# A gated recurrence of 1,024 steps: the bias moves from the sigmoid to identity passes, and the number of filler passes a step changes

## What was changed

The bias is split into three bf16 parts on GpSimd and added to the input products by three identity passes a chunk, in one step of four; the sigmoid has no bias tensor any more. The fillers become twelve a step, five in a step that adds the bias. The warm-up passes go from 40 to 85, the first block's input products begin with the parts of the weights that are ready first, and the last store of 16 steps is split into 15 and 1. One constant of the placing of VectorE's pads goes from 31 to 29.

```diff
-    WARM_UP = 40
+    WARM_UP = 85
...
-    REFILL, EDGE, BEFORE, DVE_STEP, LATE, MOST = 128, 63, 31, 18, (4, 5, 6, 7, 8), 6
+    REFILL, EDGE, BEFORE, DVE_STEP, LATE, MOST = 128, 63, 29, 18, (4, 5, 6, 7, 8), 6
...
-                    sp.wait_ge(summed_y, t_blk + 2 * BLK)
-                    sp.dma_start(y[:, x_steps(t_blk)]..., ybuf[:, parity]).then_inc(stored_y[parity], 16)
+                    ends = (BLK - 1, BLK) if last and parity else (BLK,)
+                    for first, end in zip((0,) + ends, ends):
+                        sp.wait_ge(summed_y, t_blk + BLK + end)
+                        sp.dma_start(y[:, (t_blk + first) * COLS:(t_blk + end) * COLS]...,
+                                     ybuf[:, parity, first:end]).then_inc(stored_y[parity], 16)
...
-            pool.memset(warm[:], 1.0).then_inc(warm_ready, 1)
+            pool.memset(ident[:], 0.0).then_inc(zeroed, 1)
...
+            pool.affine_select(out=ident[:], in_=ident[:], compare_op=ALU.not_equal, fill=1.0, base=0,
+                               pattern=[[-1, P]], channel_multiplier=1).then_inc(ident_ready, 1)
             pool.wait_ge(loaded_c, 48)
+            pool.tensor_tensor(bias_s[:, 1], bias_s[:, 0], upper(bias_s[:, 0]), ALU.subtract).then_inc(bias_rest, 1)
+            pool.wait_ge(bias_rest, 1)
+            pool.tensor_tensor(bias_s[:, 2], bias_s[:, 1], upper(bias_s[:, 1]), ALU.subtract).then_inc(bias_split, 1)
...
+            def add_bias(parity, j):
+                for a in range(PARTS):
+                    pe.matmul(bank[parity][j][:, 0:SET], ident[:], upper(bias_s[:, a, j:j + 1]).broadcast_to([P, SET]),
+                              start=False, stop=False, skip_group_check=True)
...
-            pe.wait_ge(x_split, BLK)
+            pe.wait_ge(x0_split, 1)
             for j in chunks:
-                pe.wait_ge(w_split["z"], j + 1)
-                for k in chunks:
-                    multiply_input(0, j, k)
+                pe.wait_ge(w_rests, j + 1)
+                for w in range(PARTS):
+                    if w == PARTS - 1:
+                        pe.wait_ge(w_split["z"], j + 1)
+                    for k in chunks:
+                        mm = multiply_input(0, j, k, w)
+                mm.then_inc(in_mm, CH)
+                if j == 0:
+                    pe.wait_ge(bias_split, 1)
+                add_bias(0, j)
...
-                        multiply_input(1 - parity, j, k)
+                        if k == CH - 1:
+                            add_bias(1 - parity, j)
+                        for w in range(PARTS):
+                            mm = multiply_input(1 - parity, j, k, w)
+                        mm.then_inc(in_mm, 1)
...
-                    for _ in chunks:
+                    for _ in range(3 * CH if k < CH - 1 else CH + 1):
                         fill(1 - parity, ARG_AT + 2 * B, PARTS * B)
...
-                nc.scalar.activation(gate_pairs(slot, j)[:, 1::2], gate_sum(slot, j), ACT.Sigmoid,
-                                     bias=bias_s[:, j:j + 1]).then_inc(gated[j], 1)
+                nc.scalar.activation(gate_pairs(slot, j)[:, 1::2], gate_sum(slot, j), ACT.Sigmoid)\
+                    .then_inc(gated[j], 1)
```

More of the change, by code:

```diff
@@ L80, in cond_resid_kernel @@
         w_third = {m: sb(f"w{m}_third", [P, CH, CH * P], bf16) for m in "zh"}
-        bias_s = sb("bias_s", [P, CH], fp32)
+        bias_s = sb("bias_s", [P, PARTS, CH], fp32)
         alpha_s = sb("alpha_s", [P, CH], fp32)
         leak = sb("leak", [P, COLS], fp32)
-        warm = sb("warm", [P, P], bf16)
+        ident = sb("ident", [P, P], bf16)
         xpart = sb("xpart", [P, 2, PARTS, BLK, COLS], fp32)
@@ L99, in cond_resid_kernel @@
         stored_y = [sem(f"stored_y{i}") for i in range(2)]
-        warm_ready = sem("warm_ready")
+        zeroed = sem("zeroed")
+        ident_ready = sem("ident_ready")
+        bias_rest = sem("bias_rest")
+        bias_split = sem("bias_split")
         w_rests = sem("w_rests")
@@ L106, in cond_resid_kernel @@
         x_split = sem("x_split")
+        x0_rest = sem("x0_rest")
+        x0_split = sem("x0_split")
         in_mm = sem("in_mm")
@@ L178, in emit @@
                         load_x(t_blk + 2 * BLK, parity)
-                    sp.wait_ge(summed_y, t_blk + 2 * BLK)
-                    sp.dma_start(y[:, x_steps(t_blk)].rearrange("p (t c) -> p t c", c=COLS), ybuf[:, parity])\
-                        .then_inc(stored_y[parity], 16)
+                    ends = (BLK - 1, BLK) if last and parity else (BLK,)
+                    for first, end in zip((0,) + ends, ends):
+                        sp.wait_ge(summed_y, t_blk + BLK + end)
+                        sp.dma_start(y[:, (t_blk + first) * COLS:(t_blk + end) * COLS].rearrange("p (t c) -> p t c", c=COLS),
+                                     ybuf[:, parity, first:end]).then_inc(stored_y[parity], 16)
             bodies(emit)
             for parity in range(2):
-                sp.wait_ge(stored_y[parity], 16 * (1 + BODIES))
+                sp.wait_ge(stored_y[parity], 16 * (1 + BODIES + parity))
         @block.gpsimd
         def _(pool):
-            pool.memset(warm[:], 1.0).then_inc(warm_ready, 1)
+            pool.memset(ident[:], 0.0).then_inc(zeroed, 1)
             pool.memset(leak[:], 0.0).then_inc(leak_link, 1)
@@ L196, in _ @@
             pool.memset(ybuf[:, 0, 1], 0.0).then_inc(summed_y, BLK)
+            pool.wait_ge(zeroed, 1)
+            pool.affine_select(out=ident[:], in_=ident[:], compare_op=ALU.not_equal, fill=1.0, base=0,
+                               pattern=[[-1, P]], channel_multiplier=1).then_inc(ident_ready, 1)
             pool.wait_ge(loaded_c, 48)
+            pool.tensor_tensor(bias_s[:, 1], bias_s[:, 0], upper(bias_s[:, 0]), ALU.subtract).then_inc(bias_rest, 1)
+            pool.wait_ge(bias_rest, 1)
+            pool.tensor_tensor(bias_s[:, 2], bias_s[:, 1], upper(bias_s[:, 1]), ALU.subtract).then_inc(bias_split, 1)
             pool.wait_ge(leak_link, 1)
@@ L227, in _, with add_y @@
                     if a == 2:
-                        pool.wait_ge(x_rest, BLK + PIECE * (k + 1))
+                        pool.wait_ge(x_rest, PIECE * (k + 1))
                     split_x(lambda a: xpart[:, 1, a, :, cols(k)], a, PIECE)
[L232 to L237, removed]
+            def add_y(parity, first, end):
+                at = slice(parity * BLK + first, parity * BLK + end)
+                pool.tensor_tensor(ybuf[:, parity, first:end, :], zu[:, at, :, 0], hist[:, at, 0, :],
+                                   ALU.add).then_inc(summed_y, end - first)
             SPLITS = {4: (1, 0), 5: (1, 1), 6: (1, 2), 8: (1, 3), 9: (2, 0), 10: (2, 1), 12: (2, 2), 13: (2, 3)}
@@ L251, in emit @@
                             pool.wait_ge(h_full[j], now + 1)
-                    elif splits or r == PIECE - 1:
+                    elif splits or r == PIECE - 1 or last and s_body == BODY - 2:
                         pool.wait_ge(leaked, now + 2)
@@ L260, in emit @@
                         if a == 2:
-                            pool.wait_ge(x_rest, now - s + 2 * BLK + PIECE * (piece + 1))
+                            pool.wait_ge(x_rest, now - s + BLK + PIECE * (piece + 1))
                         steps = slice(piece * PIECE, (piece + 1) * PIECE)
@@ L268, in emit @@
                             pool.wait_ge(stored_y[parity], dmas + 16)
-                        add_y(parity, q)
+                        add_y(parity, s if last and s_body == BODY - 1 else s + 1 - PIECE, s + 1)
+                    elif last and s_body == BODY - 2:
+                        add_y(parity, s + 2 - PIECE, s + 1)
             bodies(emit)
@@ L275, in _, with multiply_input @@
         def _(pe):
[L276 to L283, removed]
+            def multiply_input(parity, j, k, w):
+                for a in range(PARTS):
+                    mm = pe.matmul(bank[parity][j][:, 0:SET], w_block("z", w, j, k),
+                                   upper(xpart[:, parity, a, :, cols(k)]),
+                                   start=(k == w == a == 0), stop=False, skip_group_check=True)
+                return mm
+            def add_bias(parity, j):
+                for a in range(PARTS):
+                    pe.matmul(bank[parity][j][:, 0:SET], ident[:], upper(bias_s[:, a, j:j + 1]).broadcast_to([P, SET]),
+                              start=False, stop=False, skip_group_check=True)
             def multiply_state(slot, j, k, w):
@@ L292, in _ @@
             pe.wait_ge(aux_clear, 2 * CH)
-            pe.wait_ge(warm_ready, 1)
+            pe.wait_ge(ident_ready, 1)
             for _ in range(WARM_UP):
-                pe.matmul(bank[1][0][:, 0:P], warm[:], warm[:], start=True, stop=True, skip_group_check=True)
+                pe.matmul(bank[1][0][:, 0:P], ident[:], ident[:], start=True, stop=True, skip_group_check=True)
             def fill(parity, at, width):
-                pe.matmul(bank[parity][0][:, at:at + width], warm[:], warm[:, 0:width],
```

(21 more changed lines are left out.)

## The computation

```python
def step(h, z_t):
    gate = jax.nn.sigmoid(h @ Wh.T + z_t @ Wz.T + b)
    h_new = jnp.tanh(h * (1.0 - alpha) + gate * z_t)
    return (h_new, h_new)
_, hs = jax.lax.scan(step, h_t, jnp.swapaxes(z, 0, 1))
return x + jnp.swapaxes(hs, 0, 1)          # z = x: 8 sequences, 1,024 steps, 512 features
```

## The kernel as it stood

| what | value |
|---|---|
| time, median of 3 runs | 2322.47 us (2322.29 to 2323.14) |
| profiled execution: its time, span | 2326.39 us, 2324.5 us |
| granted TensorE clock, mean | 0.999 of full speed (0.50 in 8 to 10 us) |
| starts of the trios of input passes in one step | 1001.70, 1001.87, 1002.04 us |
| first state pass of step 0; last tanh begins | 17.11 us; 2321.13 us |
| last addition on GpSimd; last store issued | 0.46 us at 2321.51; 2321.99 us |

### One profiled run, no edit

How to read it: one execution, slowest core, us unless ns; L and a number is a source line. 1 busy time by engine, 2 the same in 40 slices (tenths; PEclk the granted TensorE clock), 3 DMA queues, 4 the chain that set the end, 5 groups by cost and what they waited for, 6 DMA issues and landing times.

```text
span 2324.5 us, 154486 instructions
## 1 busy us (share of the span) xinstructions
PE 2047.5 (88%) x62639; PEld 1948.3 (84%) x62639; DVE 2079.8 (89%) x17708; ACT 1303.0 (56%) x8449; POOL 329.2 (14%) x780
## 2 busy tenths in 40 slices
PE   8888888888888888888888888888888888888888
PEld 8888888888888888888888888888888888888887
DVE  8888888888898888898888898888888888888888
ACT  4555555555555555555555555555555555555555
POOL 3111111111111111111111111111111111111110
PEclk9999999999999999999999999999999999999999
DMA  2000000000000000000000000000000000000000
GB/s 62 13 23 13 22 22 14 22 13 22 23 13 23 22 14 22 14 22 22 14 22 13 23 22 13 23 21 14 22 14 22 22 13 22 13 22 22 13 18 13
DMA packets 20732, 45.55 MB, mean 20 GB/s; under 512 B 2608, under 2 KB 2608, under 8 KB 20016
## 3 DMA queue, kind: packets, MB, share of 16 engines
q1 hardware_dynamic: 19584, 35.66, 4.8%
q10 hardware_dynamic: 432, 0.02, 0.0%
HBM read 18.89 MB, written 16.78 MB: 15 GB/s over the span
## 4 chain that ended last, share of the span: by engine, by line
DVE 46%; PE 37%; ACT 11%; issue 5%; DMA 0%; POOLq 0%; DVEq 0%
PE bank L287 37%; DVE bank L492 20%; DVE bank L482 12%; ACT bank L386 11%; DVE arg_s L492 7%; DVE hist L448 4%; DVE hist L454 3%; PE bank L280 0%; DMA wz_whole<-wz_dram 0%; DVE xpart L443 0%; DVE wz_rest L426 0%; DVE wz_third L431 0%; POOLq L66 0%; ACT hist L392 0%; POOLq L251 0%
## 5 line engine op out<-in xcount | busy, mean ns | idle before, releaser
L287 PE MATMUL bank<-hist,wh_whole 128*128 128x24 bf16 x16384 | 1361.6, 175 | 269.3 <-DVE hist L454 269.2
L287 PEld LDWEIGHTS bank<-hist,wh_whole 128*128 128x128 bf16 x16384 | 1258.7, 97 | 368.2 <-DVE hist L454 368.0
L386 ACT ACTIVATE bank<-bank,bias_s 128x8 f32<-128x8 f32 x4096 | 831.5, 240 | 944.9 <-DVE bank L482 944.8
L287 PE MATMUL bank<-hist,wh_rest 128*128 128x24 bf16 x16384 | 1346.4, 173 | 0.0
L287 PE MATMUL bank<-hist,wh_third 128*128 128x24 bf16 x16384 | 1346.3, 173 | 0.0
L287 PEld LDWEIGHTS bank<-hist,wh_rest 128*128 128x128 bf16 x16384 | 1267.7, 97 | 0.0
L287 PEld LDWEIGHTS bank<-hist,wh_third 128*128 128x128 bf16 x16384 | 1238.0, 96 | 0.0
L482 DVE TENSOR_REDUCE bank<-bank 128x8 f32<-128x24 f32 x4096 | 700.9, 185 | 236.7 <-PE bank L287 236.5
L454 DVE TENSOR_TENSOR hist<-hist 128x8 f32<-128x8 f32 x4092 | 608.0, 159 | 0.0
L448 DVE TENSOR_TENSOR hist<-hist 128x8 f32<-128x8 f32 x4092 | 584.5, 164 | 0.0
L492 DVE TENSOR_TENSOR_SCAN bank<-bank,zu 128x16 f32<-128x16 f32 x3072 | 539.0, 195 | 0.0
(11 more groups left out here) (27 smaller groups left out, 684.8 us busy)
## 6 DMA issues: line engine op xcount, KB each, us to landing
xpart<-x_dram SPq DMA_DIRECT2D x64, 256.0 KB, 2.9
y_dram<-ybuf SPq DMA_DIRECT2D x64, 256.0 KB, 2.0
wz_whole<-wz_dram SPq DMA_DIRECT2D x4, 256.0 KB, 4.5
wh_whole<-wh_dram SPq DMA_DIRECT2D x4, 256.0 KB, 6.3
alpha_s<-alpha_dram ACTq DMA_DIRECT2D x1, 2.0 KB, 3.4
hist<-h_dram ACTq DMA_DIRECT2D x1, 16.0 KB, 4.0
bias_s<-bias_dram ACTq DMA_DIRECT2D x1, 2.0 KB, 4.6
```

What stands on the lines that cost most here:

```text
L287: return pe.matmul(part_sets(slot, j), w_block("h", w, j, k), upper(hist[:, (slot - 1) % BODY, :, cols(k)]), start=False, stop=False, skip ...
L386: nc.scalar.activation(gate_pairs(slot, j)[:, 1::2], gate_sum(slot, j), ACT.Sigmoid, bias=bias_s[:, j:j + 1]).then_inc(gated[j], 1)
```

## Timing with the edit

The edit saved 4.7% of the run time.

The changed kernel takes 2212.49 us (median of 4 runs, 2211.91 to 2213.33), against 2322.38 us for the kernel before, run beside it: a ratio of 0.9527, with a 95% interval of 0.9511 to 0.9544. The forecast of 2258 us, with a range of 2198 to 2322 us, was right in direction and range, and 46 us too high.

What follows compares the result with a forecast made beforehand. The prediction took the step as one loop through two sigmoids, with slack in TensorE. From 2322.5 us it took 64.5 us (63 us for 31 ns off each sigmoid, about 1.5 us at the ends): 2258 us, range 2198 to 2322 us.

Steps and rivals of the forecast that it cites:

- the size of the operand: In each sigmoid on the step's loop: reading the bias from SBUF costs at least 31 ns, at most 65 ns.
- The low end of the range: Case in which the sigmoid's bias costs all 65 ns: gain near 125 us, time 2198 us.
- two sigmoids in series, each in full: Each step crosses two sigmoids, before the scans at 1001.83 and 1002.41; 31 ns off each, 63 us in 1,024 steps.
- The fillers and the bias passes: On TensorE: eight more fillers, or three passes and one filler, end before the pass waiting for VectorE; priced at nothing.
- The start and the end: First block's inputs at full clock and the short last transfer give about 1.5 us more.
- The way to slower: TensorE fillers pace at 0.057 us, eight take 0.46 against 0.43 us of room: 2353 us; slower by over 0.2%, chance 0.10.

## Afterwards

### Why the prediction was right in direction and range, and 46 us too high

**The main cause.** The sigmoid no longer reads a bias from SBUF, and each is 80 ns shorter: 162 ns in place of 242. With that operand alone taken from the kernel before, and nothing else changed, it took 2213.05 us; with it put back into the changed kernel, as a column of zeros, 2325.87 us. The kernel before took 2325.96 us on the chip of these two runs. The prediction named this mechanism as the one that moves the step. The Trainium skill states the same cost ("ScalarE: Activation LUTs", What ACT_TABLE_LOAD costs): about 93 ns for each per-partition pointer operand against an immediate. The trace has 80 ns here, and that is the figure for this kernel.

**The step that failed: the size of the operand.** The prediction took 31 ns for each of two sigmoids, from the tanh reading PSUM (177 ns) and the tanh reading SBUF (208 ns), and took the 65 ns between sigmoid and tanh for the most that the bias could be worth. Reading a tile from SBUF in place of PSUM is not the same thing as reading one operand more, and the tanh was no floor: the sigmoid without its operand is 15 ns shorter than the tanh that reads PSUM. The measured term is 80 ns, over twice the 31 ns and above the 65 ns too. The low end of the range was also added up wrongly: 65 ns on two sigmoids in 1,024 steps are 133 us, and not the 125 us that led to 2198 us; with the 1.5 us that it expected of the kernel's start and end its own terms give 2188 us.

**A second step hid a part of that: two sigmoids in series, each in full.** With 80 ns in the prediction's own sum the two would have given 160 ns a step, 164 us, and so a time of 2157 us, below the range. The step fell by 110 ns. That the measured time lies in the range is in part luck: the term was too small, and the sum counts it twice in full. Before, the fourth scan came 1.08 us after the first sum, over first sigmoid, first scan, fourth sum and fourth sigmoid (first, second and so on are the four chunks of features). With both sigmoids shorter this way would take 0.92 us, but the scan comes at 0.97, since two other ways end there. One is the end of the state passes: in the step whose first sum starts at 1002.60 us, the last pass starts at 1002.94 and takes 0.17 us, the fourth sum starts at 1003.15, its sigmoid at 1003.38, the scan at 1003.57. The other is the first tanh: the split of its result starts on VectorE at 1003.46, and the fourth scan, the next instruction there, 0.11 us behind it. Each has one of the two sigmoids in it, so that an operand put back on either alone costs about its full 80 ns a step (2297.69 us on the fourth, 85.5 us more, and 2294.41 us on the first, 82 us more), while both cost 114 us together and not 167. With the operand on the first alone the scan comes 1.03 us after the first sum, 0.06 later, and the next state pass 0.34 us after the scan, 0.02 later. That the fourth sum waits for the last state pass is read from these starts; no run moved that pass by itself.

**The fillers and the bias passes: right.** The prediction priced them at nothing, since the last of them starts ahead of the wait for VectorE. With four fillers in every step in place of twelve or five the changed kernel took 2212.18 us, against 2212.49. The kernel before without the operand, which has no bias passes and four fillers, took 2213.05 us, and the 0.9 us are what the end of the kernel shows. The page after shows TensorE busy 100% of the span and alone on the chain; that is an effect of overlapping records, as the same time with fewer passes shows.

**The start and the end: half right.** The prediction expected about 1.5 us of the two together, from the first input passes at full clock and a short last transfer. The end gave 0.85 us: the last addition took 0.25 in place of 0.46 us and the last store carried 16 KB. The start gave nothing. The first input passes did run at full clock (the granted clock in 8 to 10 us was 1.00 of full speed, 0.50 before), but behind 85 warm-up passes the first of them started at 8.36 us, against 7.43 us before, and 12 bias passes of 0.17 us for three were added to that stretch. The first state pass started at 17.16 us, against 17.11, and the first step's last tanh at 19.22 us, against 19.23.

**The way to slower did not occur.** It had the fillers at the pace of wide passes, 0.057 us each, so that they run past the wait for VectorE. Twelve fillers spread over 0.45 us with the last record's 0.17 us in it, which is 0.025 us from start to start.

### What to carry to other kernels

In a loop bound by latency, look at every operand of the small instructions on the chain: a sum that an engine with slack can take (here TensorE, three identity passes into a bank that is summed anyway) can be worth more than its size suggests. Price it from an instruction that differs in this operand alone; two forms that differ in source, target or function are no safe bound (here they gave 31 and 65 ns, and the operand measured 80). And before two savings in one loop are added up, list the other ways that end at the same point: what is nearly as long takes over at once.

### What the runs showed of the hardware

- A sigmoid of 128x8 from PSUM to PSUM takes 242 ns with a bias column in SBUF and 162 ns without one. With a bias of zeros it takes the same 242 ns as with the real one.
- Without the operand it is 15 ns shorter, PSUM to PSUM, than the tanh of the same size from PSUM to SBUF (162 against 177 ns). The function and the target both differ there, and no run told them apart.
- Eight more passes of 24 columns ahead of a wait of TensorE cost nothing: the next state pass started 0.21 us after the start of the split that releases it, with four fillers and with twelve.
